# Attention's first loads and the check of norms placed in the first stage's last values; last stores waited for inside attention

## The edit

- The loads' semaphores and tiles move into a class `Loads`; the query tile gets a place of its own directly behind the first key group (in SBUF, the first stage's input and transposed input lie there).
- The sync engine issues the loads of the first queries, keys and values right behind the last image's query and key stores, ahead of its value stores.
- The check of norms is made between value tiles 4 and 20 of the last image.
- The sync engine no longer waits for the last stores at the end of the first stage. The waits are made in attention: by the sync engine before the second key group is loaded, by ScalarE before its first exponential, by VectorE before its first sum.

```diff
 def part_a(...)            # sync engine, image(b, more)
+                    if not more:
+                        sp.wait_ge(normed, START + CH * NC * B)
+                        sp.wait_ge(x_stored, START + 16 * B)
+                        sp.wait_ge(v_stored, START + VS)
+                        for n in range(PR):
+                            sp.wait_ge(part_stored[n], START + 16 * (NQ // PR))
+                        early_loads(sp)
                     for k0, k1 in zip(V_PIECE, V_PIECE[1:]):
...
                 image(B - 1, False)
-                sp.wait_ge(x_stored, START + 16 * B)
-                sp.wait_ge(v_stored, START + VS * B)
-                for n in range(PR):
-                    sp.wait_ge(part_stored[n], START + 16 * (NQ // PR) * B)
...
                             # TensorE, values
+                        if not more and kt == 4:
+                            key_means()
+                        if not more and kt == 10:
+                            mean_norms()
...
                             # ScalarE, evacuate_v
+                        if not more and kt == 4:
+                            act.wait_ge(image_max, START + B)
+                            nc.scalar.copy(k_norms[:], k["norm_max"][G * HD:P, 0:B, 0]).then_inc(end_act, 1)
...
                             # VectorE, values
+                        if not more and kt == 8:
+                            square_means()
+                        if not more and kt == 14:
+                            bounds()
+                        if not more and kt == 20:
+                            compare()
...
+    def stored(eng):
+        eng.wait_ge(v_stored, START + VS * B)
+        for n in range(PR):
+            eng.wait_ge(part_stored[n], START + 16 * (NQ // PR) * B)
+    return stored
...
+class Loads:
...
+    def first(self, sp):    # early_loads
+        for s in sum(self.k_loaded + self.v_loaded, []) + self.q_loaded:
+            sp.sem_inc(s, START)
+        self.load_q(sp, 0, 0)
+        self.load_k(sp, 0, 0)
...
 def part_b(...)             # sync engine, loads
+            if b == 0:
+                a_stored(sp)
+            load.load_k(sp, b, 1)
...
-        load_q(0, 0)
-        load_k(0, 0)
         c_weights()
...
                 act.sem_inc(exps, 2 * NK)
+                a_stored(act)
...
                 dve.sem_inc(added, ADDS)
+                a_stored(dve)
```

More of the change, by code:

```diff
@@ L162 @@
 EARLY = 18688
-GAP = EARLY + FIRST_GROUP
+QUERIES = EARLY + FIRST_GROUP
+GAP = QUERIES + 4 * 2 * 2 * CW
 LATE = GAP + 14464
-B_RESULTS = LATE + 4 * (2 * NK * P + NK * HG * HD + 4 * CW + 13 * HG * CW)
+B_RESULTS = LATE + 4 * (2 * NK * P + NK * HG * HD + 13 * HG * CW)
 SBUF_END = 229344
@@ L177, in __call__ @@
         t = self.nc.alloc_sbuf_tensor_at(self.prefix + name, shape, dt, offset=self.at)
-        self.at += -(-4 * math.prod(shape[1:]) // 32) * 32
+        self.at += -(-(2 if dt == BF16 else 4) * math.prod(shape[1:]) // 32) * 32
         assert self.at <= self.end, name
@@ L265, in three_passes, with part_a @@
     return nc.tensor.matmul(out, ll, rh, start=False, stop=last)
-def part_a(nc, k, B, x, w_qkv, d):
+def part_a(nc, ctx, k, B, x, w_qkv, d, early_loads):
     PR = 2 * NC
@@ L273, in part_a @@
     NQ = 4 * NC
-    with ExitStack() as ctx:
-        def sb(name, shape, dt=F32):
-            return ctx.enter_context(nc.sbuf_tensor("a_" + name, shape, dt))
+    with ExitStack() as banks:
+        sb = Region(nc, "a_", EARLY, SBUF_END)
         sems = dict(SP=[], PE=[], ACT=[], DVE=[], POOL=[])
@@ L282, in sem @@
             return sems[by][-1]
-        bank = [ctx.enter_context(nc.psum_tensor(f"a_bank{i}", [P, 512], F32)) for i in range(8)]
+        bank = [banks.enter_context(nc.psum_tensor(f"a_bank{i}", [P, 512], F32)) for i in range(8)]
         bank_t, bank_q, bank_n, bank_v = bank[0:2], bank[2:5], bank[5], bank[6:8]
@@ L426, in values, with key_means, mean_norms @@
                             gn.average_spread(pe, b + 1)
+                        if not more and kt == 4:
+                            key_means()
+                        if not more and kt == 10:
+                            mean_norms()
+                def key_means():
+                    pe.wait_ge(mean_saved, START + B)
+                    pe.wait_ge(max_taken, START + NC * B)
+                    for g in range(G):
+                        for ch in range(CH):
+                            last = nc.tensor.matmul(bank_n[:, g * B:(g + 1) * B],
+                                                    w[:, ch, C + g * P:C + (g + 1) * P], k["xn_mean"][:, ch, 0:B],
+                                                    start=ch == 0, stop=ch == CH - 1)
+                    last.then_inc(end_pe, 1)
+                def mean_norms():
+                    pe.wait_ge(end_dve, START + 2)
+                    for g in range(G):
+                        last = nc.tensor.matmul(bank_q[0][g * HD:(g + 1) * HD, 0:B], k["head_of_32"][:],
+                                                kmean2[:, g * B:(g + 1) * B], start=True, stop=True)
+                    last.then_inc(end_pe, 1)
                 pe.wait_ge(k["made"], IDENT_MADE)
@@ L441, in _ @@
                 values(B - 1, False)
[L443 to L455, removed]
             @block.scalar
@@ L526, in _ @@
                 evacuate_v(B - 1, False)
-                act.wait_ge(image_max, START + B)
-                nc.scalar.copy(k_norms[:], k["norm_max"][G * HD:P, 0:B, 0]).then_inc(end_act, 1)
             @block.gpsimd
@@ L622, in values, with square_means, bounds, compare @@
                             norm(b + 1, 0)
+                        if not more and kt == 8:
[4 more added lines that the diff above has]
+                            compare()
+                def square_means():
+                    dve.wait_ge(end_pe, START + 1)
+                    v.tensor_scalar(kmean2[:], bank_n[:, 0:G * B], SCALE, None, ALU.mult).then_inc(end_dve, 1)
+                    dve.wait_ge(end_dve, START + 1)
+                    v.tensor_tensor(kmean2[:], kmean2[:], kmean2[:], ALU.mult).then_inc(end_dve, 1)
+                def bounds():
+                    n = G * HD
+                    dve.wait_ge(image_max, START + B)
+                    dve.wait_ge(bound_zero, START + 1)
+                    dve.wait_ge(end_act, START + 1)
+                    q2 = k["norm_max"][0:n, 0:B, 0]
+                    v.scalar_tensor_tensor(out=bound[0:n, 0:B], in0=q2, scalar=(SLACK / SCORE_BOUND) ** 2, in1=k_norms[:],
+                                           op0=ALU.mult, op1=ALU.mult).then_inc(end_dve, 1)
+                    dve.wait_ge(end_pe, START + 2)
+                    v.scalar_tensor_tensor(out=bound[0:n, B:2 * B], in0=q2, scalar=(SLACK / MEAN_BOUND) ** 2,
+                                           in1=bank_q[0][0:n, 0:B], op0=ALU.mult, op1=ALU.mult).then_inc(end_dve, 1)
+                    v.tensor_reduce(worst[:, 0:1], w[:, :, 2 * C:3 * C], AX.XY, ALU.max, apply_absolute_value=True) \
+                        .then_inc(end_dve, 1)
+                    dve.wait_ge(end_dve, START + 5)
+                    v.tensor_scalar(bound[:, 2 * B:2 * B + 1], worst[:, 0:1], 1.0 / WV_BOUND, None, ALU.mult) \
+                        .then_inc(end_dve, 1)
+                    dve.wait_ge(end_dve, START + 6)
+                    v.reduce_max(worst[:, 0:1], bound[:], AX.X).then_inc(end_dve, 1)
+                def compare():
+                    dve.wait_ge(end_pool, START + 1)
+                    v.tensor_scalar(k["bounded"][:], worst[:, 1:2], 1.0, None, ALU.is_le).then_inc(end_dve, 1)
                 for c in range(NC):
@@ L676, in last_stage @@
     ROW, ROWS, QUADS = 64, 8, 2
-    early = Region(nc, "c_", EARLY, GAP)
+    early = Region(nc, "c_", EARLY, QUERIES)
     gap = Region(nc, "c_", GAP, LATE)
@@ L1089, in last_stage, with __init__, sem, second_group @@
     return sems, sync, tensor, scalar, gpsimd, vector
-def part_b(nc, ctx, k, B, d, after):
+PIECE = [0, 3, 6, 12, 18, NK]
+PIECES = len(PIECE) - 1
+class Loads:
+    def __init__(self, nc, ctx, d):
+        self.nc, self.ctx, self.d = nc, ctx, d
+        first_group = Region(nc, "b_", EARLY, QUERIES)
+        self.k_st = [[first_group(f"k_st0_{s}", [P, NK * P], F32R) for s in range(2)]]
+        self.v_st = [first_group("v_st0", [P, NK, HG * HD])]
+        self.q_st = Region(nc, "b_", QUERIES, GAP)("q_st", [P, 2, 2, CW], F32R)
+        self.k_loaded, self.v_loaded = [], []
+        for g in range(G):
+            self.k_loaded.append([self.sem(f"k_loaded{g}_{n}") for n in range(PIECES)])
+            self.v_loaded.append([self.sem(f"v_loaded{g}_{n}") for n in range(PIECES)])
+        self.q_loaded = [self.sem(f"q_loaded{s}") for s in range(2)]
+    def sem(self, name):
+        return self.ctx.enter_context(self.nc.semaphore("b_" + name))
+    def second_group(self, sb):
+        self.k_st.append([sb(f"k_st1_{s}", [P, NK * P], F32R) for s in range(2)])
```

(42 more changed lines are left out.)

## The program it belongs to

```python
qkv = jnp.einsum('bhwc,cd->bhwd', _gn(x), w_qkv)      # 56*56 = 3136 tokens, 3 x 8 heads x 32
q, k, v = (qkv[0], qkv[1], qkv[2])                    # after reshape and transpose
attn = softmax(jnp.einsum('bnqd,bnkd->bnqk', q * scale, k * scale))
x = x + einsum('bhwc,cd->bhwd', einsum('bnqk,bnkd->bnqd', attn, v), w_proj)
# layer 1, the last stage here: x + (sigmoid attention along each row of pixels, of _gn(x))
```

## The kernel as it stood

| what | value |
| --- | --- |
| time, median of 3 runs | 3046.8 us (3045.51 to 3047.97) |
| the profiled execution: its own time, its span | 3050.84 us, 3048.8 us |
| busy share: TensorE, VectorE, ScalarE | 97%, 91%, 89% |
| exponentials of attention (ScalarE) | 2800 instructions, 2380.5 us busy |
| transfer rate in the first four of 40 slices of the span | 301, 300, 314, 281 GB/s |
| transfer rate in most slices of attention | 50 to 55 GB/s |

### Its profile

The page is one execution under the profiler, slowest core; times in us unless marked ns, Lnnn a source line. Parts: engine busy times, 40 slices in busy tenths (PEclk is TensorE's granted clock), DMA queues, the critical chain, the costliest instruction groups (busy, mean ns, idle before and its releaser), DMA issues.

```text
span 3048.8 us, 76805 instructions
## 1 busy us (share of the span) xinstructions
PE 2970.1 (97%) x32412; PEld 1390.8 (46%) x32412; DVE 2781.9 (91%) x2013; ACT 2719.1 (89%) x3445; POOL 434.0 (14%) x581
## 2 busy tenths in 40 slices
PE   7998999999999999999999999999999999998999
PEld 6887333333333333333333333333333333335887
DVE  5664899999999999999999999999999999997654
ACT  5555899999999999999999999999999999993444
POOL 2222011111111111111111111111111111113220
PEclk9999999999999999999999999999999999998999
DMA  8887522342234223422342234223422334224432
GB/s 301 300 314 281 168 49 52 53 124 54 51 53 125 55 50 53 123 52 55 53 123 53 53 53 123 52 55 53 123 52 55 53 59 112 55 48 151 152 92 74
DMA packets 144221, 301.77 MB, mean 99 GB/s; under 512 B 19576, under 2 KB 116304, under 8 KB 142864
## 3 DMA queue, kind: packets, MB, share of 16 engines
q1 hardware_dynamic: 119472, 207.72, 19.9%
q0 software_dynamic: 24416, 89.28, 17.9%
HBM read 117.43 MB, written 103.80 MB: 73 GB/s over the span
## 4 chain that ended last, share of the span: by engine, by line
ACT 47%; issue 23%; PE 10%; DVE 8%; DMA 1%; POOL 0%; SPq 0%; ACTq 0%; DVEq 0%
ACT b_prob L1453 46%; DVE b_other L1294 4%; DVE b_total L1294 3%; PE c_bank L263 2%; PE c_bank L264 2%; PE c_bank L265 2%; DVE b_total L1290 1%; DMA b_total<-b_prob 1%; PE b_scores L1264 1%; PE c_bank L883 1%; PE c_bank L839 1%; PE b_scores L1235 1%; PE b_out L1245 1%; PE c_bank L871 0%; DMA b_k_st<-k_scratch 0%
## 5 line engine op out<-in xcount | busy, mean ns | idle before, releaser
L1453 ACT ACTIVATE b_prob<-b_scores 128x448 f32<-128x448 f32 (+1 forms) x2800 | 2380.5, 918 | 21.4 <-PE b_scores L1235 17.1
L1245 PE MATMUL b_out<-b_prob,b_v_st 128*32 128x448 f32 x11200 | 1342.3, 551 | 0.8 <-ACT b_att L1300 0.6
L1235 PE MATMUL b_scores<-b_q_st,b_k_st 32*128 32x448 f32 x16800 | 1237.0, 395 | 16.2 <-DMA b_k_st<-k_scratch 11.7
L1235 PEld LDWEIGHTS b_scores<-b_q_st,b_k_st 32*128 32x128 f32 x16800 | 695.3, 183 | 1057.8 <-ACT b_prob L1453 930.2
L1294 DVE TENSOR_TENSOR b_other<-b_other,b_prob 128x1792 f32<-128x1792 f32 x560 | 1131.2, 2020 | 6.2 <-DVE b_total L1294 0.5
L1294 DVE TENSOR_TENSOR b_total<-b_total,b_prob 128x1792 f32<-128x1792 f32 x560 | 1127.4, 2013 | 0.2 <-ACT b_prob L1453 0.2
L1245 PEld LDWEIGHTS b_out<-b_prob,b_v_st 128*32 128x32 f32 x11200 | 227.4, 108 | 438.8 <-issue 428.4
L1586 POOL DMA_DIRECT2D b_total<-b_prob x55 | 46.6, 848 | 1188.6 <-ACT b_prob L1453 1095.4
L939 ACT ACTIVATE c_fg<-c_bank,c_bias_fg 32x448 f32<-32x448 f32 x56 | 35.1, 626 | 121.1 <-PE c_bank L265 120.3
L599 DVE SCALAR_TENSOR_TENSOR a_parts<-a_bank,a_parts 128x448 fp32r<-128x448 f32 x112 | 69.8, 623 | 63.6 <-ACT a_parts L496 63.6
L1290 DVE TENSOR_TENSOR b_total<-b_prob 128x1792 f32<-128x1792 f32 x56 | 112.9, 2016 | 15.2 <-ACT b_prob L1453 15.2
(11 more groups left out here) (145 smaller groups left out, 2054.8 us busy)
## 6 DMA issues: line engine op xcount, KB each, us to landing
b_total<-b_other POOLq DMA_DIRECT2D x55, 896.0 KB, 6.9
q_scratch<-a_parts SPq DMA_DIRECT2D x56, 448.0 KB, 6.9
k_scratch<-a_parts SPq DMA_DIRECT2D x56, 448.0 KB, 7.1
b_q_st<-q_scratch SPq DMA_DIRECT2D x56, 448.0 KB, 3.4
b_total<-b_prob POOLq DMA_DIRECT2D x55, 448.0 KB, 6.6
a_x_in<-in_x SPq DMA_DIRECT2D x28, 448.0 KB, 7.3
xT_scratch<-a_xT SPq DMA_DIRECT2D x4, 3136.0 KB, 10.3
att_scratch<-b_att SPq DMA_DIRECT2D x56, 224.0 KB, 1.9
```

Source lines behind the costliest of these rows:

```text
L1235: last = nc.tensor.matmul(scores[:, bank_of(side, h), 0:CW], k_st[g][ks][rows, cols], q_st[rows, slot, qs, :], start=n == 0, stop=n == len ...
L1245: last = nc.tensor.matmul(out_ps[h * HD:(h + 1) * HD, 0:CW], v_st[g][:, kt, h * HD:(h + 1) * HD], prob[:, ring, h, :], start=kt == 0, stop ...
L1453: nc.scalar.activation(prob[0:m, n % RING, to, :], scores[0:m, of, 0:CW], ACT.Exp, bias=-SHIFT) \
```

## Expected

The handover into attention was taken as the bound: 28.0 us of transfers to 302.8 plus 1.5 us put the first exponential at 304.3 instead of 309.7, a gain of 5.4 us, giving 3041.4 us (range 3038.0 to 3046.0).

## Timing with the edit

Run time stayed within half a per cent, down by 0.25%.

The changed kernel takes 3039.6 us (median of 12 runs, 3035.3 to 3044.3), the kernel before 3048.5 us in the same comparison (12 runs, 3043.9 to 3052.1). The ratio is 0.9975 with a 95% interval of 0.9968 to 0.9983: 7.6 us faster, between 5.2 and 9.8 (the two medians alone lie 8.9 us apart).

A forecast was written before the change was run, and what follows sets the result against it.

The forecast's parts named there:

- The rest of the kernel only moves with the handover: Behind the handover into attention ScalarE paces the work, so the rest of the kernel should only move with it.
- The loads go out near 278 us, the engines meet soon after the values, the first scores could start near 300.5: At the stage border: loads out near 278 us, engines meeting near 297.5 instead of 300.5, scores possible near 300.5.
- ScalarE then waits for the last value store, which stands behind 5.3 MB of loads: Inside attention, ScalarE and VectorE wait until the last value store lands, behind keys 3.2, values 1.6, queries 0.5 MB.
- 10.9 MB at 390 GB/s from 274.8 us on, and 1.5 us for the landing: first exponential at 304.3: Transfers before attention take 28.0 us, to 302.8; landing and fifteen waits add 1.5 us; first exponential near 304.3.
- The lowered clock of the first scores stays: At attention's start TensorE's lowered clock (0.62 granted over 308 to 321) stays, since TensorE still idles before the scores.
- The check may stall TensorE by under 1 us inside the values, which the store queue hides: In the last image's values, the check's small operations may stall TensorE by under 1 us, hidden by the store queue.
- Likeliest within 0.2% (0.61), faster by more 0.32: Chances for the whole kernel's time: within 0.2% 0.61, faster by over 0.2% 0.32, slower by over 0.2% 0.07.
- The way to a slower kernel: loads and stores at 300 GB/s together: At the border, 10.9 MB would last 36.4 us, first exponential near 312.7, time about 3050 us; slower by over 0.2%: 0.07.

## Looking back

### Why the prediction came out as it did

The main cause of the gain: three things that followed one another at the border between the stages (the last value store's landing, the engines' meeting with their way into the block, the first keys' load) now run side by side. From the first copy of the last image's values to attention's first exponential the profile shows 27.45 us instead of 33.13, 5.7 us less. The handover, from the last copy of values to that exponential, fell by 6.8 us (14.64 to 7.85), but 1.1 us of this is work on the check that now stands among the values. The measured gain is 7.6 us, 5.2 to 9.8.

The forecast was 5.4 us faster, counted from 3046.8 us: 3041.4 us in a range of 3038 to 3046. Measured were 3039.6 us, beside 3048.5 us for the kernel before. Point by point:

- *The rest of the kernel only moves with the handover.* No run contradicts this, but it is not shown to the microsecond. With loads, waits and check all moved back and only the tiles left in their new places the ratio was 0.9997 (0.9988 to 1.0006). The 1.9 us between 7.6 and 5.7 us lie inside the interval, and no run assigns them. In the changed kernel and the six others that keep its places of tiles the time fell more than the stretch from the first value copy did, by about 1 to 3 us, so a small gain from what all seven share stays possible.
- *The loads go out near 278 us, the engines meet soon after the values, the first scores could start near 300.5.* The loads went out at 276.3 us, in a profile whose values began 2.3 us earlier (274.23 instead of 276.55). The first work after the meeting started 1.7 us after the last copy, the scores 4.7 us after it, at 298.55, where 300.5 would have been 5.5 us after it. Sizes off by less than a microsecond, direction right.
- *ScalarE then waits for the last value store, which stands behind 5.3 MB of loads.* This was the step that mattered and it held: ScalarE's idle time of 7.48 us is put down to that store, and the store took 7.4 us from issue to landing instead of 4.7. With three of the five pieces of keys and values issued after the stores it took 3.0 us, the wait for it was gone, and the handover fell to 5.52 us. The Trainium skill's page "DMA: Bandwidth & Descriptors", section "Queues, rings and completion order", says that each transfer engine takes the descriptors of a ring in order; the 7.4 and 3.0 us agree. By the Trainium skill's page "DMA: Bandwidth & Descriptors", section "Anatomy of one DMA — SWDGE (gpsimd) path" (about 2 us fixed and bytes at 436 GB/s, fitted on transfers that GpSimd issues), an undelayed store of 640 KB would take an estimated 3.5 us; the trace shows 3.0 for this store, which the sync engine issues.
- *10.9 MB at 390 GB/s from 274.8 us on, and 1.5 us for the landing: first exponential at 304.3.* The sum came out, in part by luck. The exponential started at 301.68, 2.6 us early, but 2.3 us of that was there when the values began; counted from the first value copy the forecast is 304.3 - 276.55 = 27.75 us and the profile shows 27.45. Two terms were off and cancelled. The forecast's stretch begins 1.75 us before the first value copy; over the same stretch of the changed kernel, 272.5 to 300.5 us, the queues moved 10.3 MB and not 10.9. The first stage's stores of queries and keys were done by 276.2 us, 2.0 us after the first value copy, while in the kernel before they had kept the queues full until 281, 4.5 us after it. And the pace was not 390 GB/s all along: 99 GB/s from 276.2 to 278.2 us, before the loads arrived, 407 from 290.3 to 300.5, and 367 on the whole. So the bulk took 28.0 us, as forecast. From its end to the exponential it was 1.2 us, not 1.5. Why fewer bytes were left is open: from 236 to 274.8 us the changed kernel and the six others that keep its places of tiles moved 400 to 406 GB/s, the one profile of the kernel before 379, and no run tells the places from the scatter of executions.
- *The lowered clock of the first scores stays.* It did, with 0.50 granted from 300 to 309 us, the 1.2 GHz level, though the pause of TensorE was 4.75 us instead of 11.66. With it stayed the slow start of attention: from the first exponential to the second sum of VectorE it is 9.1 us in both kernels.
- *The check may stall TensorE by under 1 us inside the values, which the store queue hides.* The stall was larger, the hiding right. The values took 1.1 us longer from the first copy to the last (19.60 instead of 18.49). Yet with the check put back at the end the exponential started 27.26 us after the first value copy, against 27.45, and the ratio did not change (0.9974): both kernels wait for the same store.
- *Likeliest within 0.2% (0.61), faster by more 0.32.* The ratio of 0.9975 is a quarter of a per cent, so the less likely of the two came out, by a small margin: the interval reaches 0.9983. The 5.7 us that the profile shows would be 0.19%. The other 1.9 us are not assigned, so no step of the forecast is shown to have decided this.
- *The way to a slower kernel: loads and stores at 300 GB/s together.* It did not happen; they ran at 407 GB/s from 290.3 to 300.5 us.

The parts need one another. With the store waits put back at the block's end, early loads and early check are left, and from the first value copy to the first exponential it is 33.05 us, as good as before (3045.2 us; 0.9983 to 1.0002): the engines wait for a store that the loads delay. With the late waits alone it is 31.58 us (3044.0 us). With late waits and early check, but loads in attention, it is 30.09 us (3042.6 us). With late waits and early loads, but the check at the end, it is 27.26 us (3040.6 us), the whole gain. So the early check is worth 1.5 us where the loads wait for the engines' meeting, and nothing where the last store decides. Only what comes last in each case counts.

### What to carry to other kernels

At a border between stages, list what the next stage's first instruction needs and what each need waits for; taking one need off the path pays only up to the next one, so move all of them and look at which ends last then. Measure from a point ahead of everything that was moved: work taken from behind a mark to in front of it shortens the stretch behind the mark (here by 1.1 us) without making the kernel faster. Transfers issued early stand in front of the stores issued after them: send ahead only what the first instructions use (here two of five pieces of keys and values, which left 5.52 instead of 7.85 us from the last copy of values to the first exponential in the profiles, while the times, 3037.5 and 3039.6 us, do not separate the two) and the rest behind the stores that someone waits for. Put the wait for a store at the first instruction that overwrites its source or reads its target, not at a point where all engines meet.

### What the runs showed of the hardware that was not expected

- Loads into SBUF and stores to DRAM mixed in the queues moved 407 GB/s over 10.2 us (290.3 to 300.5), no less than loads alone in the kernel before (390 over 308 to 321, 403 over 321 to 331).
- With its first queries, keys and values loaded (issued from 276.34 to 285.1 us, 3.5 to 8.8 us to landing), TensorE still sat idle for 4.75 us between the last work of one block and the first scores of the next, 3.0 us of it after the first work of GpSimd behind the meeting; the profile shows no releaser for it but its own issue.
- TensorE's clock fell after its work had resumed. In the changed kernel it stayed full through the 4.6 us without work, fell during the first scores and stayed at 0.50 for the 9 us after that, in which TensorE was busy for 6.1 us. In the kernel before it had been at 0.50 for the whole stretch from 300 to 308 us when the scores began, so their first tile took 1.49 us there and 1.25 us here. One window of the kernel before, then those of the changed kernel (stretch, its us, busy us of TensorE, weight loads, VectorE, ScalarE and GpSimd, granted clock, transfer share, GB/s):

```profile
300.00:308.00 8.00, 0.00 (x0) 0.00 (x0) 0.00 (x0) 0.00 (x0) 0.41 (x4) 0.50 0.42 134
```

```profile
293.90:298.50 4.60, 0.00 (x0) 0.00 (x0) 0.00 (x0) 0.30 (x1) 0.41 (x4) 1.00 1.01 416
298.50:300.00 1.50, 1.25 (x12) 0.67 (x12) 0.00 (x0) 0.00 (x0) 0.00 (x0) 0.62 1.02 399
300.00:309.00 9.00, 6.08 (x48) 2.82 (x52) 2.03 (x1) 5.18 (x6) 0.61 (x1) 0.50 0.70 219
309.00:311.00 2.00, 2.00 (x24) 0.77 (x28) 0.20 (x1) 1.93 (x3) 0.00 (x0) 0.97 0.99 353
```
